# One of two row-exchange DMAs moved from SyncE's queue to ScalarE's, in the first chunk of the second layer

## Chip, cores and metric

The kernel runs on the 8 cores of one Trainium2 chip, all with the same program and with different data. The metric is the device time in microseconds (us) of the slowest core, as the median of several executions.

## What is computed

A sequence batch x of shape (4, 1024, 128) is normalised to xn and goes through two branches, whose outputs are added to x: a grouped-query attention block with windows of 32 (with its own feed-forward part), and a two-layer transformer with local attention in windows of 64. The change lies in the second branch, in its layer 1. Cut to what matters there:

```python
for l in range(2):                       # layer l
    h = shift_token(x)
    q, k, v = split(h @ wqkv[l], 3)      # 8 heads of 64 features each
    q = l2norm(q) * q_scale[l];  k = l2norm(k) * k_scale[l]
    # rotary_xpos
    q = q * cos * scale + rotate_half(q) * sin * scale
    k = k * cos / scale + rotate_half(k) * sin / scale
    x = x + local_attention(q, k, v) @ wo[l]
    h = layernorm(shift_token(x))
    a, g = split(h @ w1[l] + b1[l], 2)
    x = x + (a * gelu(g)) @ w2[l] + b2[l]
```

## The kernel before

Each core owns half a sequence and computes 640 places of it (516 of its own and those that its windows look back on). The places are worked in two chunks: chunk 0 (places 64 to 383 here, 320 columns) and chunk 1 (256 columns). Features lie on the 128 partitions.

For each layer and chunk, queries and keys are made in 8 tiles, k = 0 to 7. A tile goes this way:

- TensorE makes the product (`query_key`, L516) in one of four rotating PSUM banks.
- ScalarE, in `raw_tile(l, c, k)`, copies it times the learned scale into the first half of the buffer `both` (L1098, the raw copy), and then writes its square to `sq` (L1102). The square also gives the bank back to TensorE and feeds the sums of squares (`sum_squares`, L552).
- Rotating a vector needs each feature's partner. The features are laid out so that partners stand on neighbouring partitions, 2i and 2i + 1. So the partner's rows are fetched by DMA, from SBUF to SBUF: even rows of the second half of `both` from the odd rows of the first, and odd rows from the even ones. Two tiles (an even k and the odd one after it) make a pair, and a pair is exchanged together by two DMAs of 160 KB each in chunk 0, `r = 0` (even rows) and `r = 1` (odd rows). Both are issued by SyncE (L426), which waits for the pair's second raw copy (`raw_rdy`).
- VectorE waits for both DMAs (`rot_rdy`), multiplies the pair and its exchanged rows with the tables (`times_tables`, L1362), and adds the halves into `qk` (`rotated`, L1373). That also frees the pair's place in `both`, which has room for four pairs.

In layer 1, chunk 0, tiles 0 and 1 are made ahead, during the feed-forward part of layer 0; tiles 2 to 7 follow, and then the eight tiles of chunk 1. I call chunk 0's pairs A (k = 0, 1), B (2, 3), C (4, 5) and D (6, 7). Engines work through their instructions in program order. TensorE puts the output product of the grouped branch (`a_output`, L880) between the products of tile 3 and tile 4 and another behind tile 7. VectorE's order there is: tables A, tables B, rotated A, `group_output(0)` (L1572), tables C, rotated B, `floor_sums(0)` (L1590), tables D, rotated C, and so on. `floor_sums` needs the sums of squares of all eight tiles of the chunk.

Of the kernel before, what the change touches and what calls it, by code (L numbers as in the profile page):

```python
# [81 lines left out]
RAWS, SQUARES = 8, 8  # L82
# [10 lines left out]
def qk_use(l, c, k):  # L93

    if c:
        return USE0[f"mix{l}{k}"]
    if l:
        return USE0["ahead"] + k if k < AHEAD else USE0[f"qk{l}{c}"] + k - AHEAD
    return USE0[f"qk{l}{c}"] + k


def qk_tile(k):

    return (k + 4) % B_QK


def values_use(l, t):
    return USE0[f"val{l}{t}"]
# [23 lines left out]
def width(s):  # L132
    return s.stop - s.start
# [7 lines left out]
def gc(c):  # L141

    return from_place(c, START)


def fc(l, c):

    return gc(c) if l == LAYERS - 1 else qc(c)
# [7 lines left out]
def bc(l, c, k):  # L156

    return from_place(c, 0 if l == 0 and k < 4 else Q0)
# [35 lines left out]
def program(nc, x, first, group, turns, fold, late, wb, tabs, cbf, out):  # L194
    ctx = ExitStack()
    with ctx:
        def sb(name, shape, dt=F32):
            return ctx.enter_context(nc.sbuf_tensor(name, shape, dt))

        def sem(name):  # L200
            return ctx.enter_context(nc.semaphore(name))
# [22 lines left out]
        def doubled(mask, windows, repeat):  # L224
# [49 lines left out]
        both = sb("both", [P, RAWS // 2, 2, 2, CH])  # L274
# [36 lines left out]
        raw_rdy, prod_rdy, sum_rdy, turned = (sem(n) for n in (  # L311
            "raw_copied", "rotary_products", "group_sums_rotated", "rows_rotated"))
# [3 lines left out]
        rot_rdy = [sem(f"rows_exchanged{s}") for s in range(RAWS // 2)]  # L316
# [37 lines left out]
        def taken(eng, i):  # L354

            eng.wait_ge(drained[i % RING], i // RING + 1)
# [6 lines left out]
        def pair(br, c, k):  # L363

            return c * 2 + k if br < 0 else 4 + br * 16 + c * 8 + k
# [8 lines left out]
        def on(l, t):  # L374

            return l * TILES + t
# [28 lines left out]
        with nc.Block() as block:  # L405

            @block.sync
            def _(sp):
                for c, tt in enumerate(CHUNK_TILES):
                    sp.dma_start(x_tok[:, tt[0]:tt[-1] + 1, :], x[:, tt[0]:tt[-1] + 1, :]).then_inc(x_in[c], 16)  # L410
                sp.dma_start(group_s[:, :], group).then_inc(group_in, 16)
                sp.wait_ge(group_in, 16)
                for dst, src, signal in (
                        (cbf_s[:, :], cbf, mask_in), (wb_s[:, 0, :], wb[:, 0, :], wb0_in),
                        (tab_s[:, 0:4, :], tabs, tab_b_in), (fold_s[:, :], fold, fold_in),
                        (late_s[:, :], late, late_in), (wb_s[:, 1, :], wb[:, 1, :], wb1_in)):
                    sp.dma_start(dst, src).then_inc(signal, 16)


                for two in range(LAYERS * CHUNKS * B_QK // 2):  # L420
                    jb, slot = 2 * two, 2 * two % RAWS
                    l, c, k = jb // (CHUNKS * B_QK), jb // B_QK % CHUNKS, jb % B_QK
                    w = width(bc(l, c, k))
                    sp.wait_ge(raw_rdy, jb + 2)
                    for r in range(2):
                        sp.dma_start(both[r::2, slot // 2, 1, :, 0:w], both[1 - r::2, slot // 2, 0, :, 0:w])\  # L426
                          .then_inc(rot_rdy[slot // 2], 16)
                    if c == CHUNKS - 1 and k == B_QK - 2:
                        if l:
                            sp.wait_ge(win_heads, on(l, 0))  # L430
                        for cc, tt in enumerate(CHUNK_TILES):
                            t0, t1 = tt[0], tt[-1] + 1
                            for t in tt:
                                taken(sp, values_use(l, t))
                            u0, u1 = max(t0, 1), min(t1, TILES - 1)
                            sp.dma_start(vS[64:128, u0:t1, :], vB[0:64, u0:t1, :]).then_inc(v_shifted[cc], 16)
                            sp.dma_start(vS[0:64, t0 + 1:u1 + 1, :], vB[64:128, t0:u1, :]).then_inc(v_shifted[cc], 16)
                for c, tt in enumerate(CHUNK_TILES):
                    sp.wait_ge(out_rdy, c + 1)
                    t0, t1 = max(tt[0], 1), tt[-1] + 1  # L440
                    if c == 0:
                        sp.dma_start(out[0:P - START, :], x_tok[START:P, 0, :]).then_inc(out_done, 16)
                    sp.dma_start(out[t0 * P - START:t1 * P - START, :].rearrange("(t p) d -> p t d", p=P),
                                 x_tok[:, t0:t1, :]).then_inc(out_done, 16)
                sp.wait_ge(out_done, 16 * (CHUNKS + 1))
# [59 lines left out]
            def _(pe):  # L505
# [34 lines left out]
                def query_key(l, c, k):  # L540
                    o = qk_tile(k) * P
                    product(qk_use(l, c, k), [(wb_s[:, l, o:o + P], hT[:, bc(l, c, k)])])
# [368 lines left out]
                for l in range(LAYERS):  # L911
# [97 lines left out]
                    def mlp_output(c):  # L1009
                        pe.wait_ge(hidden_gated, (l * CHUNKS + c + 1) * 3)  # L1010
                        product(ffn_use(l, c), [(w2_s[0:w, l, f, :], oT[0:w, f, fc(l, c)]) for f, (_, w) in enumerate(HID_T)])
# [59 lines left out]
            def _(act):  # L1071
# [19 lines left out]
                def raw_tile(l, c, k):  # L1091

                    i, jb, w = qk_use(l, c, k), pair(l, c, k) - 4, width(bc(l, c, k))
                    act.wait_ge(mm_full, i + 1)
                    if jb >= RAWS:
                        act.wait_ge(turned, (jb - RAWS) // 2 + 1)
                    g = V_L + l * VL_N + VL_QS + qk_tile(k) // 4
                    act.activation(both[:, jb % RAWS // 2, 0, jb % 2, 0:w], bank[:, i % RING, 0:w], ACT.Identity,  # L1098
                                   scale=vec_s[:, g:g + 1]).then_inc(raw_rdy, 1)
                    if jb >= SQUARES:  # L1100
                        act.wait_ge(ss_done, (jb - SQUARES) // 4 + 1)
                    act.activation(sq[:, jb % SQUARES, 0:w], bank[:, i % RING, 0:w], ACT.Square).then_inc(drained[i % RING], 1)  # L1102

                def group_attention():
# [25 lines left out]
                    for n in range(A_PIECES + 2):  # L1130
                        if n < A_PIECES:
                            probs(n)
                        if n == 5:
                            rows(0)
                        if n == A_PIECES:
                            raw_tile(0, 0, 1)
                        if n == 8:
                            keep(0)
                        if n >= 2:
                            lay(n - 2)  # L1140
                        if n == A_PIECES - 1:
                            rows(1)
                            raw_tile(0, 0, 0)
                        if n == A_PIECES:
                            raw_tile(0, 0, 2)
# [108 lines left out]
                for half in range(2):  # L1254
                    r = slice(64 * half, 64 * half + 64)
# [5 lines left out]
                for l in range(LAYERS):  # L1261
# [15 lines left out]
                    if l == 0:  # L1277
                        for c in range(CHUNKS):
                            i, w = USE0["a_ln"] + c, width(gc(c))
# [37 lines left out]
                    w = width(fc(l, 1))  # L1317
# [19 lines left out]
            def _(dve):  # L1337
# [27 lines left out]
                def rotated(l, q):  # L1365

                    c, k = q * 2 // B_QK, q * 2 % B_QK
                    n, s = rows_pair(l, c, k), bc(l, c, k)
                    t, w = qk_tile(k), width(s)
                    if l and q == 0:  # L1370
                        dve.wait_ge(win_scored, on(l, 0))
                    dve.wait_ge(prod_rdy, n + 1)
                    dve.tensor_tensor(qk[:, t:t + 2, s], both[:, n % (RAWS // 2), 0, :, 0:w],  # L1373
                                      both[:, n % (RAWS // 2), 1, :, 0:w], ALU.add).then_inc(turned, 1)
# [518 lines left out]
```

## Time and profile before

| | us |
|---|---|
| median of 3 executions | 181.4 (181.18 to 181.54) |
| the profiled execution | 180.48 |
| its span on the slowest core (core 1) | 178.7 |
| spans of the eight cores | 177.1 to 178.7 |
| busy on the slowest core: TensorE, VectorE, ScalarE, GpSimd | 159.6, 125.1, 113.8, 20.4 |

The span runs from a core's first to its last instruction, so 1.8 us of the profiled execution's time lie around it. The granted TensorE clock is 1.000 on every core. Unless another core is named, times below are those of core 1, in us from the start of its span. A row of a timeline gives start, duration, engine, line, operation, what it writes and reads, and in brackets how long the engine sat idle before it and what ended that.

### The profile page before, as it was taken

To read this page: it belongs to the slowest core of one execution; us is meant where nothing else is said; L and a number is where in the kernel's file an instruction comes from. 1 tells how busy PE (TensorE), PEld (TensorE's weight loads), DVE (VectorE), ACT (ScalarE), POOL (GpSimd) and SP (SyncE) were. 2 spreads that over 40 slices of the span, in tenths; PEclk is the share of its full clock that TensorE was granted. 3 is DMA by queue.
4 is the path that set the end of the run, shared out by engine and by line. 5 is a ranking of instruction groups with operands and counts; after the bars stand their busy time and mean duration, and the time that the engine had idled before them with its cause. 6 is when DMAs were issued, how large, how long until landed. Compare 5 with 4: busy or idle time off the path is not lost.

```text
span 178.7 us, 4125 instructions; the slowest of 8 cores (177.1 to 178.7 us)
## 1 busy us (share of the span) xinstructions
PE 159.6 (89%) x1593; PEld 106.5 (60%) x1593; DVE 125.1 (70%) x272; ACT 113.8 (64%) x310; POOL 20.4 (11%) x32
## 2 busy tenths in 40 slices
PE   0599989999989999999899989988889988798992
PEld 0368667665555446567896658654224756686781
DVE  1847797437999958999626562879997899553353
ACT  2614766996585636989645688646551899945830
POOL 6024592000000000023100000000000022200000
PEclk9999999999999999999999999999999999999999
DMA  6499980025223071000000002332344000000002
GB/s 140 114 264 322 318 286 6 6 96 205 86 72 105 0 192 47 4 0 4 2 4 0 2 0 73 130 107 104 117 119 116 4 2 4 0 6 0 0 4 59
DMA packets 7039, 13.92 MB, mean 78 GB/s; under 512 B 848, under 2 KB 5332, under 8 KB 6636
## 3 DMA queue, kind: packets, MB, share of 16 engines
q1 hardware_dynamic: 6840, 13.50, 24.8%
q8 instruction: 13, 0.21, 0.5%
q10 hardware_dynamic: 180, 0.15, 0.3%
q14 instruction: 6, 0.05, 0.1%
HBM read 6.44 MB, written 0.26 MB: 38 GB/s over the span
## 4 chain that ended last, share of the span: by engine, by line
PE 51%; DVE 28%; ACT 9%; DMA 6%; issue 4%; SPq 1%; POOL 1%; ACTq 0%; DVEq 0%
PE bank L516 13%; DVE both L1362 6%; PE bank L1006 6%; PE bank L859 5%; DMA both<-both 4%; DVE qk L1373 4%; DVE negb L1453 3%; PE bank L804 3%; PE bank L763 3%; PE bank L780 3%; PE bank L510 2%; ACT a_prob L1172 2%; PE bank L634 2%; ACT both L1098 2%; DMA x_tok<-x 2%
## 5 line engine op out<-in xcount | busy, mean ns | idle before, releaser
L1362 DVE TENSOR_TENSOR both<-both,tab_s 128x1024 f32<-128x1024 f32 (+2 forms) x16 | 22.2, 1387 | 6.3 <-DMA both<-both 6.3
L1172 ACT ACTIVATE a_prob<-bank,negb,inv_norm 128x128 f32<-128x128 f32 x40 | 17.9, 471 | 8.3 <-DVE negb L1450 7.2
L1098 ACT ACTIVATE both<-bank,first_s 128x256 f32<-128x256 f32 (+2 forms) x32 | 16.4, 513 | 8.6 <-PE bank L516 4.4
L516 PE MATMUL bank<-hT,wb_s 128*128 128x256 f32 (+2 forms) x64 | 19.9, 426 | 1.1 <-DVE hT L1514 0.7
L502 POOL TENSOR_TENSOR a_prob<-a_prob,recb 128x512 f32<-128x512 f32 x6 | 6.2, 1039 | 120.0 <-DVE recb L1482 120.0
L516 PEld LDWEIGHTS bank<-hT,wb_s 128*128 128x128 f32 x64 | 11.0, 189 | 6.4 <-issue 1.7
L1102 ACT ACTIVATE sq<-bank 128x256 f32<-128x256 f32 (+2 forms) x32 | 13.5, 422 | 0.0
L780 PE MATMUL bank<-first_s,a_prob 128*128 128x128 f32 x72 | 11.2, 283 | 1.8 <-DVE a_prob L1470 1.2
L1179 ACT ACTIVATE a_prob<-bank,negb,inv_norm 128x128 f32<-128x128 f32 x32 | 12.8, 495 | 0.0
L1373 DVE TENSOR_TENSOR qk<-both 128x512 f32<-128x512 f32 (+2 forms) x16 | 12.3, 768 | 0.0
L1006 PE MATMUL bank<-hT,w_g 128*128 128x256 f32 (+5 forms) x48 | 12.1, 394 | 0.0
L510 PE MATMUL bank<-idle_s 128*128 128x512 bf16 (+2 forms) x41 | 11.2, 356 | 0.0
L763 PE MATMUL bank<-qk 64*64 64x128 f32 x288 | 11.0, 275 | 0.0
L763 PEld LDWEIGHTS bank<-qk 64*64 64x64 f32 x288 | 8.6, 132 | 3.9 <-issue 3.9
L516 PE MATMUL bank<-wb_s,hT 128*128 128x512 f32 x20 | 10.5, 624 | 0.0
L1453 DVE TENSOR_REDUCE negb<-bank 128x8 f32<-128x1024 f32 x8 | 9.7, 1218 | 1.0 <-PE bank L763 1.0
L1274 ACT ACTIVATE vB<-bank 128x512 f32<-128x512 f32 x10 | 5.9, 592 | 6.9 <-PE bank L516 6.8
L1006 PEld LDWEIGHTS bank<-hT,w_g 128*128 128x128 f32 (+1 forms) x48 | 8.5, 178 | 2.8 <-DVE hT L1502 0.3
L780 PEld LDWEIGHTS bank<-first_s,a_prob 128*128 128x128 f32 x72 | 7.7, 140 | 3.9 <-DVE a_prob L1470 1.9
L1694 DVE SCALAR_TENSOR_TENSOR oT<-bank,bias,sq 128x256 f32<-128x256 f32 (+5 forms) x12 | 5.8, 499 | 5.8 <-ACT sq L1314 5.7
L859 PE MATMUL bank<-oT,late_s 128*128 128x128 f32 (+2 forms) x64 | 9.2, 286 | 0.6 <-ACT oT L1198 0.6
L1198 ACT ACTIVATE oT<-bank 128x512 f32<-128x512 f32 (+1 forms) x10 | 5.9, 588 | 5.5 <-PE bank L804 5.5
(179 smaller groups left out, 341.3 us busy)
## 6 DMA issues: line engine op xcount, KB each, us to landing
both<-both SPq DMA_DIRECT2D x16, 128.0 KB, 2.1
both<-both SPq DMA_DIRECT2D x12, 160.0 KB, 2.2
wb_s<-wb SPq DMA_DIRECT2D x2, 768.0 KB, 12.7
tab_s<-tabs SPq DMA_DIRECT2D x1, 1280.0 KB, 10.4
late_s<-late SPq DMA_DIRECT2D x1, 1152.0 KB, 17.1
fold_s<-fold SPq DMA_DIRECT2D x1, 1098.0 KB, 14.3
vS<-vB SPq DMA_DIRECT2D x4, 256.0 KB, 3.1
both<-both SPq DMA_DIRECT2D x4, 192.0 KB, 2.8
```

Of the source, the lines that this page charges most:

```text
L510: pe.matmul(free, idle_s[:, 0:P], idle_s[:, 0:free.shape[1]], start=True, stop=True, skip_group_check=True)
L516: mm = pe.matmul(bank[0:m, i % RING, 0:n], lhs, rhs, start=(q == 0), stop=(q == len(parts) - 1))
L763: mm = pe.matmul(o, qk[r, h, q0:q0 + 64], qk[r, 4 + h, q0 - B_WIN:q0 + 64], start=False, stop=(h == 3), skip_group_check=True)
L780: mm = pe.transpose(turn_bank[g][:, h * P:(h + 1) * P], prob[:, t % 2, g, h, :], ident_s[:, :])
L859: mm = pe.matmul(dst[:, a - s.start:z - s.start], wob_s[:, l, f, :], oT[:, f, a:z], start=(f == 0), stop=(f == 3), skip_group_check=True)
L1006: pe.matmul(bank[0:w, hidden_place(l, c, f, part), 0:width(fc(l, c))], w1_g[:, l, o:o + w], hT[:, fc(l, c)], start=True, stop=True).then_i ...
L1098: act.activation(both[:, jb % RAWS // 2, 0, jb % 2, 0:w], bank[:, i % RING, 0:w], ACT.Identity, scale=vec_s[:, g:g + 1]).then_inc(raw_rdy, 1)
L1102: act.activation(sq[:, jb % SQUARES, 0:w], bank[:, i % RING, 0:w], ACT.Square).then_inc(drained[i % RING], 1)
L1172: ins = act.activation(prob[:, t % 2, 0, h, :], s_bank[t % 2][:, 0, h * P:(h + 1) * P], ACT.Exp, bias=negb[:, t % 2, 0, h:h + 1], scale=scale,
L1362: dve.tensor_tensor(z, z, tab_s[:, r:r + 2, s].unsqueeze(2).to_broadcast([P, 2, 2, w]), ALU.mult).then_inc(prod_rdy, 1)
L1373: dve.tensor_tensor(qk[:, t:t + 2, s], both[:, n % (RAWS // 2), 0, :, 0:w], both[:, n % (RAWS // 2), 1, :, 0:w], ALU.add).then_inc(turned, 1)
L1453: link(dve.tensor_reduce(b_, s_bank[t % 2].rearrange("p g (h k) -> p g h k", h=4), AX_X, ALU.max, negate=True))
```

## The change

In layer 1, chunk 0, SyncE issues only the even rows' DMA of each of the four pairs. The odd rows' DMA is issued by ScalarE in `raw_tile`, behind the raw copy of the odd tile and a wait for that copy's own signal, and ahead of the tile's square. Everything else, the DMAs' sizes too, stays.

```diff
+def odd_rows_by_act(l, c, k):
+
+    return l == 1 and c == 0
...
                     sp.wait_ge(raw_rdy, jb + 2)
-                    for r in range(2):
+                    for r in range(1 if odd_rows_by_act(l, c, k) else 2):
                         sp.dma_start(both[r::2, slot // 2, 1, :, 0:w], both[1 - r::2, slot // 2, 0, :, 0:w])\
                           .then_inc(rot_rdy[slot // 2], 16)
...
                     act.activation(both[:, jb % RAWS // 2, 0, jb % 2, 0:w], bank[:, i % RING, 0:w], ACT.Identity,
                                    scale=vec_s[:, g:g + 1]).then_inc(raw_rdy, 1)
+                    if k % 2 and odd_rows_by_act(l, c, k):
+                        act.wait_ge(raw_rdy, jb + 1)
+                        n = jb % RAWS // 2
+                        act.dma_start(both[1::2, n, 1, :, 0:w], both[0::2, n, 0, :, 0:w]).then_inc(rot_rdy[n], 16)
                     if jb >= SQUARES:
                         act.wait_ge(ss_done, (jb - SQUARES) // 4 + 1)
                     act.activation(sq[:, jb % SQUARES, 0:w], bank[:, i % RING, 0:w], ACT.Square).then_inc(drained[i % RING], 1)
```

## Rows read from the trace of the kernel before

**Rows 1.** The page's first line: the span of the slowest core.

```profile
span 178.7 us, 4125 instructions; the slowest of 8 cores (177.1 to 178.7 us)
```

**Rows 2.** Chain that ended last, core 1, 113 to 134 us: start, duration, what.

```profile
113.48 0.54 ACT both L1098
...
114.03 0.59 SPq L426
...
114.67 3.30 DMA both<-both
...
117.99 1.49 DVE both L1362
...
133.36 0.19 DVE rsp L1616
```

**Rows 3.** Timeline of VectorE: core 1, then core 0 (two rows).

```profile
117.99 1.49 DVE L1362 TENSOR_TENSOR both<-both,tab_s 128x1280 f32<-128x1280 f32 x1 [1.33 <-DMA both<-both]
...
114.37 1.49 DVE L1362 TENSOR_TENSOR both<-both,tab_s 128x1280 f32<-128x1280 f32 x1 [1.87 <-DMA both<-both]
...
116.91 1.48 DVE L1362 TENSOR_TENSOR both<-both,tab_s 128x1280 f32<-128x1280 f32 x1
```

**Rows 4.** SyncE's exchange issues one by one: pair A's first, then pair C's two.

```profile
L426 SPq DMA_DIRECT2D both<-both x1: 633/633/633, 109.1 to 109.1; - x1
...
DMA to landing us min/median/max: 2.2/2.2/2.2
...
L426 SPq DMA_DIRECT2D both<-both x2: 593/594/594, 114.0 to 114.7; - x2
...
DMA to landing us min/median/max: 2.6/2.9/3.3
```

**Rows 5.** Stretches of core 1: busy us, DMA share, GB/s (last two columns).

```profile
110.30:110.90 0.60, 0.60 (x5) 0.51 (x3) 0.17 (x1) 0.60 (x3) 0.00 (x0) 1.00 0.72 265
110.90:111.10 0.20, 0.20 (x2) 0.19 (x1) 0.00 (x0) 0.20 (x2) 0.00 (x0) 1.00 0.16 58
111.10:111.70 0.60, 0.60 (x4) 0.52 (x3) 0.00 (x0) 0.41 (x2) 0.00 (x0) 1.00 0.72 263
...
116.50:117.10 0.60, 0.60 (x4) 0.39 (x3) 0.16 (x1) 0.00 (x0) 0.00 (x0) 1.00 0.06 11
```

**Rows 6.** A stretch of core 1 with no exchange; pair C's issues on core 2.

```profile
147.90:148.00 0.10, 0.10 (x4) 0.02 (x3) 0.08 (x1) 0.10 (x1) 0.00 (x0) 1.00 0.82 164
...
L426 SPq DMA_DIRECT2D both<-both x2: 594/1104/1615, 112.6 to 113.3; - x2
...
DMA to landing us min/median/max: 3.2/3.2/3.3
```

**Rows 7.** Timeline of ScalarE's queue: its second load at the start of the kernel.

```profile
1.17 0.67 ACTq L1073 DMA_DIRECT2D turns_s<-turns  x1
```

**Rows 8.** Timeline of ScalarE, core 1, 108 to 121 us.

```profile
108.99 0.45 ACT L1102 ACTIVATE sq<-bank 128x320 f32<-128x320 f32 x1
109.90 0.53 ACT L1098 ACTIVATE both<-bank,first_s 128x320 f32<-128x320 f32 x1 [0.47 <-PE bank L516]
...
112.73 0.53 ACT L1098 ACTIVATE both<-bank,first_s 128x320 f32<-128x320 f32 x1 [1.23 <-PE bank L516]
...
114.68 0.53 ACT L1098 ACTIVATE both<-bank,first_s 128x320 f32<-128x320 f32 x1 [0.35 <-PE bank L516]
...
115.43 0.53 ACT L1098 ACTIVATE both<-bank,first_s 128x320 f32<-128x320 f32 x1
115.84 0.45 ACT L1102 ACTIVATE sq<-bank 128x320 f32<-128x320 f32 x1
117.38 0.48 ACT L1098 ACTIVATE both<-bank,first_s 128x256 f32<-128x256 f32 x1 [1.09 <-PE bank L516]
...
120.31 0.47 ACT L1098 ACTIVATE both<-bank,first_s 128x256 f32<-128x256 f32 x1 [0.88 <-DVE qk L1373]
```

**Rows 9.** Timeline of TensorE, core 1: sums of squares of tiles 4 to 7.

```profile
117.27 0.74 PE L552 MATMUL bank<-sq,fold_s 128*32 128x320 f32 x8
```

## Prediction

> **What bounds the kernel now.** I read the cores' spans first. The slowest core's span is 178.7 us [rows 1], and the profiled execution took 180.48 us, so 1.78 us lie around the span. The median of the runs shown is 181.4, which is 0.92 above the profiled execution. I take differences from the trace and put them on the median.
>
> Then I read the chain that ended last around the change [rows 2]. Up to pair C it runs ScalarE raw copy (ends at 114.02), SyncE's first issue (114.03), SyncE's second issue (114.67), its transfer, and VectorE's multiplication at 117.99. From there to 133.36 the chain is VectorE's own work almost without a gap. So what sets the end here is the moment at which VectorE starts on pair C: whatever comes earlier there comes earlier at 133.5, as long as nothing else is late behind it.
>
> VectorE's timeline says what it waits for [rows 3]. It sat idle for 1.33 us before pair C at 117.99, so it was free at 116.66. That is all that can be won at this place.
>
> The issues one by one say why pair C is late [rows 4]. Pair A's first DMA landed 2.2 us after its issue began. Of pair C the first landed 2.6 us after 114.03, at 116.6, and the second 3.3 us after 114.67, at 117.97. An undisturbed second would have landed at 116.87.
>
> The stretches show where the extra 1.1 us come from [rows 5]. For pair A the 16 DMA engines are busy in two blocks: 0.72 x 0.60 = 0.43 us of all engines for the first transfer, a weak stretch of 0.2 us (share 0.16), and 0.43 us for the second. Behind pair C there is a stretch of 0.6 us with a share of 0.06, which is about one engine of 16: one engine works something off while 15 have finished, and the landing waits for it. A lone burst at 147.9 [rows 6] is what that engine most likely had in front: 164 GB/s x 0.1 us = 16 KB, and 0.82 x 0.1 x 16 = 1.3 engine-us. That reads as one packet of 16 KB that holds one engine for 1.3 us. The Trainium skill (Runtime: NRT & Kernel Launch, Instruction fetch mechanics) says that a sequencer refills its instructions in blocks of 16 KiB by a DMA queue of its own; the trace agrees in the 16 KB of the burst, and doesn't show whose it was.
>
> Other cores have the same delay elsewhere. On core 2 it meets pair C's first transfer, and SyncE's second issue is stretched to 1.6 us [rows 6]. On core 0 it meets pair B, whose multiplication waited 1.87 us and began at 114.37; pair C's follows without a wait at 116.91 [rows 3]. That is 2.54 us after B's, VectorE's own work between the two.
>
> **The change, part by part.**
>
> *SyncE's queue.* Four issues go away. SyncE had nothing else to do there; its next issue waits for ScalarE. Worth nothing by itself.
>
> *The second transfer starts earlier.* ScalarE can issue the odd rows when its copy is done, at the moment when SyncE issues the even rows. The second issue moves forward by 114.67 - 114.03 = 0.64 us [rows 2]. The transfer doesn't move forward by as much. Both transfers use the same 16 engines, and one alone keeps them full for 0.43 us [rows 5]. If the second has to be moved behind or between the first's packets, the pair lands 0.43 us after a lone transfer, where it landed 0.64 us after it: a gain of 0.64 - 0.43 = 0.21 us. That is the weak 0.2 us between the two blocks of pair A, closed. If the engines could carry both at once, the gain would be 0.64 us. I take 0.21, because the rows show the engines near their full share inside a block. The Trainium skill (DMA: Bandwidth & Descriptors, Issuing engines are not separate DMA queues) says that DMAs of different issuing engines run on the same 16 DMA engines and interleave, and that only the sequencer's issue time is saved. By its first half the gain is 0.21, by its second half read alone 0.64; no row of this trace shows exchanges from two queues at once.
>
> *ScalarE is held up by each issue.* No row shows ScalarE issuing this DMA. Its load at the start held its queue for 0.67 us [rows 7]; SyncE's exchanges took 0.59 to 0.63 us [rows 4], and 1.6 us when stretched [rows 6]. I take 0.62, with 0.6 and 1.6 as bounds. A square started 0.41 us after its raw copy (115.84 after 115.43 [rows 8]), overlapping it, and the next raw copy 0.34 us after the square (115.43 is 0.75 after 114.68). Now it starts after the copy (0.53), the issue (0.62) and some 0.04 of hand-over, 1.19 after it: each odd tile's square is 0.78 us later. What stands behind it, pair by pair [rows 8]:
>
> - Pair A. The square of tile 1 moves from 108.99 to 109.77. The next raw copy can follow 0.34 us later, at 110.11 instead of 109.90, so pair B is issued 0.21 us later. With the 0.21 won, B lands as before.
> - Pair B. Raw copy 3 starts at 110.11 + 0.75 = 110.86, its square at 112.05, and that ends at 112.5. Raw copy 4 waits for TensorE until 112.73, and raw copy 5 begins at 113.48 [rows 2], so pair C's issue doesn't move. This cover is what keeps the gain whole: without it C would lose the 0.2 us too.
> - Pair C. Square 5 starts at 113.48 + 1.19 = 114.67, raw copy 6 at 115.01 instead of 114.68, raw copy 7 at 115.76 instead of 115.43. Pair D's issue is 0.33 us late, at 115.76 + 0.55 = 116.31, and it lands 2.2 + 0.43 later, at 118.9. VectorE wants it only after pair C's multiplication and its other work there, 2.5 us after 117.99 by the spacing of rows 3, so some 1.6 us of cover.
> - Pair D. Square 7 starts at 115.76 + 1.19 = 116.95 and ends at 117.40. The sums of squares of tiles 4 to 7 run from 117.27 to 118.01 and take tile 7 last [rows 9], so TensorE is hardly held up. Raw copy 8 waits for TensorE until 117.38 anyway.
>
> ScalarE's cost is therefore zero, covered by its waits for TensorE (0.47, 1.23, 0.35 and 1.09 us in [rows 8]). If the issue took 1.6 us each time, raw copy 6 would start 1.3 us late and square 7 another 1.8 late (ends near 119.4), TensorE and raw copy 9 would move by over 1 us, and the first waits of chunk 1 would be hit: raw copy 10 has 0.88 us of idle time to give [rows 8]. So the price begins at about 1.5 us an issue, and at 1.6 I put it at 0.1 to 0.5 us.
>
> *What the gain does later.* VectorE starts C at 117.78 instead of 117.99, and all that follows to 133.5 is its own work. Chunk 1's raw copies from tile 10 on wait for VectorE (0.88 us [rows 8]), so they move along. Sum: -0.21 from the start of C, 0 from ScalarE, 0 from SyncE: 178.7 - 0.2 = 178.5 for the span, 180.3 for that execution, **181.2 us** on the median.
>
> On a core where the delay meets pair B, B's landing decides. It is issued 0.21 us later and takes 0.21 less, so such a core gains about nothing. The slowest core of the profile is of the other kind, and the cores behind it are close (177.1 to 178.7 [rows 1]), which also caps what core 1's gain can bring.
>
> **Rivals.**
>
> *More is won (22%).* The transfers overlap fully (0.64), or the pair is through the engine before the 16 KB packet. In the latter case C would land near 114.03 + 2.2 + 0.43 = 116.66, when VectorE comes free: up to 1.33 us. For it: the packet met the tail of pair C's first transfer (2.6 for 2.2) and the whole of its second. Against: every one of the three cores quoted has the delay on one pair or another, and all must escape it. I price it at 0.5 to 1.0 us, 180.4 to 180.9.
>
> *The transfer's earlier start is hidden (14%).* The 16 KB packet sets the landing by itself; whatever was queued behind it waits till it is done, and on core-0-like cores B's later issue eats the rest. Time 181.4. For it: on core 2 SyncE's second issue was itself held up by 1.0 us, so an earlier one would be held up the same.
>
> *Slower (18%).* Two queues' packets of 1.28 KB alternate on the engines and each transfer gets slower. The pair lands later than before once moving both takes more than 0.43 + 0.64 = 1.07 us, where two blocks take 0.86; that is 24% more. At twice the time, 1.72 us, C starts 0.65 us later: 182.0. For it: on core 2 the queue backed up behind one busy engine, and on ScalarE the same back-up would hold compute. Against: the even rows' transfer alone runs at full share.
>
> **How the numbers follow.** My forecast, a gain of about 0.2, has 46%; its own range is 181.0 to 181.4. A measurement of this kernel can tell 0.2%, which is 0.36 us, from no change. So most of the forecast (38 of 46) counts as the same, and 8 as faster. Faster: 22 + 8 = 30%. Same: 38 + 14 = 52%. Slower: 18%. The range reaches to 180.5, which takes in the full overlap (180.8) and most of the escape, and to 181.9, short of the doubled transfer. That leaves out some 6% below and 10% above.
>
> **What would show it.** ScalarE's queue has four exchange issues of about 0.6 us, each starting within 0.05 us of SyncE's. The DMA stretches of pair A have one block of about 0.9 us instead of two with a weak 0.2 us between. Pair A's multiplication begins about 0.2 us sooner after raw copy 0 than before, pair C's likewise. Raw copy 2 comes 0.2 us later, raw copies 6 and 7 0.3 us later. VectorE has no new wait between C and the end of chunk 1. I am wrong if an issue on ScalarE takes well over 0.7 us, if the pair's two transfers need over 1.07 us, or if the 16 KB packet falls elsewhere than on B or C.

## The result and the profile after

| | before | changed |
|---|---|---|
| median of 19 executions each, us | 181.72 | 181.16 |
| ratio, 95% interval | | 0.9968 (0.9953 to 0.9983) |
| the profiled execution, its span, us | 180.48, 178.7 | 181.16, 179.4 |

The change made the kernel faster by 0.32%, 0.58 us (0.31 to 0.85). I had forecast 0.2 us, with 181.2 as the time. In some executions the cores of one die ran at a lower clock; ratios leave these out, and on two of the chips they were so many that e1, e2, e3 and e8 have no ratio and e4's compares with such executions alone. For these five I go by a distance inside the trace.

That distance is from the start of raw copy 0 (layer 1, chunk 0) to the start of VectorE's tables C, **"C"** below. What follows C to the end of the span took 60.7 us before, and 60.7 to 61.0 after, so an earlier C is an earlier end, less 0.3 us at most. On core 1 before, raw copy 0 is the line below and tables C starts at 117.99 [rows 3].

```profile
107.84 0.53 ACT L1098 ACTIVATE both<-bank,first_s 128x320 f32<-128x320 f32 x1
```

One profile gives eight cores, so eight values of C. The last column counts the cores on which a packet of 16 KB on one of the engines held a pair up; it is TensorE's next block of instructions, as e5 and the runs with it show below.

| | C on the 8 cores, us | mean | pair B (in two cases A) hit by the packet |
|---|---|---|---|
| before | 10.05 10.15 10.03 10.36 10.11 10.31 10.26 10.10 | 10.17 | B on 4 of 8 |
| changed | 9.32 10.49 10.73 10.53 8.91 9.13 10.17 8.86 | 9.77 | 0 |
| changed, again (e11) | 10.64 10.17 10.20 9.87 9.95 8.84 8.88 9.89 | 9.80 | 0 |
| e1, pair A alone | 9.75 9.76 10.48 10.48 9.69 10.15 10.10 10.26 | 10.08 | B on 1 |
| e2, pair B alone | 10.44 10.30 10.41 10.43 10.06 10.36 10.34 9.83 | 10.27 | 0 |
| e3, pair C alone | 10.10 10.51 10.24 9.87 10.61 10.26 10.04 9.98 | 10.20 | B on 2 |
| e8, pairs A and B | 10.43 10.38 10.29 10.91 10.34 9.91 10.03 10.81 | 10.39 | 0 |
| e5, before + 12 matmuls | 10.16 10.01 9.85 10.07 9.91 10.04 10.15 10.15 | 10.04 | A on 8 |
| e12, the same again | 10.19 9.98 10.34 10.25 10.00 10.33 10.15 10.05 | 10.16 | A on 8 |
| e9, changed + 12 | 8.87 8.87 9.25 9.10 9.00 8.91 8.87 8.95 | 8.98 | 0 |

The page of the changed kernel shows that the bytes moved to the second queue: before, the exchanges were on q1 alone (13.50 MB there, 0.15 MB on q10). The 13 packets of q8, "instruction", make 0.21 MB, 16 KB each; the line is the same before.

```profile
q1 hardware_dynamic: 6264, 12.84, 24.2%
q10 hardware_dynamic: 756, 0.81, 1.3%
q8 instruction: 13, 0.21, 0.5%
```

The issues one by one, core 3 (L1108 is ScalarE's, L431 SyncE's): pair A's, then pair C's. They answer to [rows 4].

```profile
L1108 ACTq DMA_DIRECT2D both<-both x1: 692/692/692, 109.4 to 109.4; - x1
DMA to landing us min/median/max: 2.6/2.6/2.6
...
L431 SPq DMA_DIRECT2D both<-both x1: 632/632/632, 109.4 to 109.4; - x1
DMA to landing us min/median/max: 2.2/2.2/2.2
...
L1108 ACTq DMA_DIRECT2D both<-both x1: 632/632/632, 114.3 to 114.3; - x1
DMA to landing us min/median/max: 4.3/4.3/4.3
```

Both issues begin together. The odd rows land 2.6 us after that, where they used to land some 0.64 + 2.2 = 2.84 after the first issue: 0.24 won by these rounded numbers. VectorE's tables A say it more finely: they begin 3.90 to 3.95 us after raw copy 0 on the eight cores, where they began at 4.14 to 4.20, so 0.25 earlier. The stretch between the two blocks, weak in [rows 5], is full on core 3:

```profile
110.40:110.90 0.50, 0.50 (x3) 0.38 (x2) 0.29 (x2) 0.50 (x3) 0.00 (x0) 1.00 0.48 182
110.90:111.10 0.20, 0.20 (x2) 0.19 (x1) 0.00 (x0) 0.20 (x2) 0.00 (x0) 1.00 1.06 384
111.10:111.70 0.60, 0.60 (x4) 0.51 (x4) 0.00 (x0) 0.60 (x2) 0.00 (x0) 1.00 0.74 267
```

ScalarE's timeline on core 3 shows the price of an issue: the square starts 1.30 us after its raw copy, not 0.41, and the next raw copy 2.37 us after raw copy 0, where it was 2.06 (109.90 [rows 8] less 107.84, on core 1).

```profile
108.81 0.53 ACT L1103 ACTIVATE both<-bank,first_s 128x320 f32<-128x320 f32 x1
109.37 0.69 ACTq L1108 DMA_DIRECT2D both<-both  x1
110.11 0.44 ACT L1111 ACTIVATE sq<-bank 128x320 f32<-128x320 f32 x1 [0.77 <-ACT both L1103]
110.44 0.52 ACT L1103 ACTIVATE both<-bank,first_s 128x320 f32<-128x320 f32 x1
```

VectorE's tables A, B and C on core 3, then B and C on core 7 (raw copy 0 at 108.07 and 107.53):

```profile
112.01 1.49 DVE L1371 TENSOR_TENSOR both<-both,tab_s 128x1280 f32<-128x1280 f32 x1 [1.30 <-DMA both<-both]
114.39 1.49 DVE L1371 TENSOR_TENSOR both<-both,tab_s 128x1280 f32<-128x1280 f32 x1 [0.89 <-DMA both<-both]
118.60 1.49 DVE L1371 TENSOR_TENSOR both<-both,tab_s 128x1280 f32<-128x1280 f32 x1 [1.59 <-DMA both<-both]
...
113.84 1.49 DVE L1371 TENSOR_TENSOR both<-both,tab_s 128x1280 f32<-128x1280 f32 x1 [0.87 <-DMA both<-both]
116.39 1.49 DVE L1371 TENSOR_TENSOR both<-both,tab_s 128x1280 f32<-128x1280 f32 x1
```

On core 7 C waits for nothing: it is bound by VectorE. On core 3 it waits 1.59 us, longer than any core did before. The reason is in the stretches of core 3:

```profile
115.05:115.10 0.05, 0.05 (x2) 0.05 (x1) 0.05 (x1) 0.05 (x1) 0.00 (x0) 1.00 2.17 328
...
116.60:117.60 1.00, 1.00 (x8) 0.62 (x9) 0.41 (x2) 0.32 (x1) 0.00 (x0) 1.00 0.05 8
```

328 GB/s x 0.05 us is the 16 KB packet, booked where it starts (0.35 us before pair C's data), with 2.17 x 0.05 x 16 = 1.7 us of one engine. Then comes one engine's tail, 116.6 to 117.6. Each core has one such packet in this part of the program, in both kernels. Before, it began 4.6 to 5.1 us after raw copy 0 on four cores (inside pair B) and 6.7 to 7.5 on the other four (ahead of or in C). In the changed kernel's profile it began at 5.8 to 6.0 on five cores, behind B and in the gap before C, and at 6.7 to 7.0 on three. How long the packet holds its engine counts as well. In that gap packets of 0.9 and 1.2 us cost nothing (cores 4 and 7, C at 8.9), one of 1.4 us cost 0.2 (core 5), and one of 2.8 us still reached C (core 1, 10.49). On each of the six cores where C waited for an exchange, tables C began 1.78 to 1.87 us after the packet's end (core 3: some 115.1 + 1.7 = 116.8, and 118.60): what C waits for there is the end of the packet and what its engine then has left to move.

### The profile page after: what moved, and what is told of

Same layout as the page of the kernel before. It is cut to its first block, busy times and chain, and to the rows that moved or that the text cites. A ratio compares the mean times of both kernels' runs of the same rounds, so it can differ in the third digit from the quotient of the medians.

```text
span 179.4 us, 4125 instructions; the slowest of 8 cores (176.9 to 179.4 us)
## 1 busy us (share of the span) xinstructions
PE 160.4 (89%) x1593; PEld 106.9 (60%) x1593; DVE 125.1 (70%) x272; ACT 114.0 (64%) x310; POOL 20.4 (11%) x32
## 4 chain that ended last, share of the span: by engine, by line
PE 51%; DVE 28%; ACT 9%; DMA 6%; issue 4%; POOL 1%; SPq 0%; ACTq 0%; DVEq 0%
PE bank L521 13%; DVE both L1371 6%; PE bank L1011 6%; PE bank L864 5%; DMA both<-both 4%; DVE qk L1382 4%; DVE negb L1462 3%; PE bank L809 3%; PE bank L768 3%; PE bank L785 3%; PE bank L515 2%; ACT a_prob L1181 2%; PE bank L639 2%; ACT both L1103 2%; DMA x_tok<-x 2%
```

## Experiments

### e1, e2, e3: which pair carries the gain

The edit is the condition in `odd_rows_by_act`, one pair at a time:

```diff
-    return l == 1 and c == 0
+    return l == 1 and c == 0 and k < 2          # e1; e2: 2 <= k < 4; e3: 4 <= k < 6
```

> ScalarE issues the odd rows of pair A alone; B, C and D are issued by SyncE as before. Theory 1 (a 16 KB packet that comes while B is on the engines waits behind both transfers when they come from two queues): B is issued by SyncE alone here, so the packet can still part B's two transfers; tables C starts 10.0 to 10.4 us after raw copy 0 on all cores as before, and the time is within 0.1% of before. Theory 2 (the packet misses B only because B comes 0.3 us later): pair A's hold on ScalarE makes B 0.3 us late here too, so B is spared, tables C starts at 8.9 to 9.4 us on about half the cores, and the time falls by about 0.3%.

> ScalarE issues the odd rows of pair B alone, which comes at its old time because pair A does not hold ScalarE. Theory 1: B's multiplication is never late by a packet (starts 6.0 to 6.3 us after raw copy 0 on all cores), tables C starts near 9.1 us on about half the cores, and the time falls by 0.2 to 0.3%. Theory 2: B is hit on about half the cores as before (multiplication at 7.5 to 7.8), and the time is within 0.1% of before.

> ScalarE issues the odd rows of pair C alone. The prediction's own step (C lands 0.2 us sooner): tables C starts 0.2 us earlier where B was not hit, and the time falls by 0.1%. If the gain came from B, cores with B hit keep their start of tables C at 10.1 to 10.4 and the time does not move by more than 0.1%.

Measured: no single pair gives it (the table: means of 10.08, 10.27 and 10.20 against 10.17). None of the three has a ratio, so what I expected of the times is untested. In e1 neither expectation came: C lay at 9.69 to 10.48, and nowhere at 9.4 or less. But the parts tell things apart. In e1 B is issued 0.3 us late from one queue, and on core 2 the packet starts with B's data, so that B waits 2.55 us; on the other seven it comes later. In e2 B comes on time from two queues and waits 0.3 us on all eight cores. All on core 2: tables B of e1, then tables B and tables C of e2.

```profile
114.77 1.49 DVE L1371 TENSOR_TENSOR both<-both,tab_s 128x1280 f32<-128x1280 f32 x1 [2.55 <-DMA both<-both]
```

```profile
112.74 1.49 DVE L1371 TENSOR_TENSOR both<-both,tab_s 128x1280 f32<-128x1280 f32 x1 [0.33 <-DMA both<-both]
117.16 1.49 DVE L1371 TENSOR_TENSOR both<-both,tab_s 128x1280 f32<-128x1280 f32 x1 [1.80 <-DMA both<-both]
```

So B is spared in e2 as theory 1 said, and yet its gain did not come: on seven of the eight cores the packet began at 6.9, close before C, and C waited 1.2 to 1.8 us. On the eighth (core 1) it began at 5.5, at the end of B's data, and held its engine for 2.8 us, so that C waited 1.7. My expectation of 9.1 on half the cores was wrong. On e3's cores where B was spared, C lay at 9.87 to 10.51: the 0.25 us earlier landing is inside the packet's scatter.

### e8: pairs A and B together

```diff
+    return l == 1 and c == 0 and k < 4
```

> ScalarE issues the odd rows of pairs A and B alone. Pair A's hold makes B 0.3 us late and B comes from two queues, as in the changed kernel, while C is issued by SyncE alone. If these two together put the packet into the gap behind B: packet at 5.8 to 6.0 on about half of the cores, tables C there at 9.1, and 0.2 to 0.3% under before. If pair C's own two queues are needed too: tables C at 10.0 to 10.5 on all cores.

Measured: B spared on all eight cores, C at 9.91 to 10.91, mean 10.39. B late by 0.3 us and from two queues is not enough for the gain. Here the packet began at 6.8 to 7.0 on most cores. Eight cores of one execution may not show how often it falls into the gap behind B, so I don't conclude that pair C's own queues matter.

### e5, e6, e7, e12: whose packet it is, and what its place is worth

```diff
                 pe.wait_ge(idle_set, 1)
+                for _ in range(12):             # e6 and e7: 30
+                    pe.matmul(head_bank[0][:, 0:1], idle_s[:, 0:P], idle_s[:, 0:1], start=True, stop=True, skip_group_check=True)
```

> The kernel before with 12 extra one-column matmuls (24 instructions) in TensorE's idle time at the start. If the 16 KB packet is TensorE's instruction fetch, its place moves with TensorE's program: 24 instructions at about 10 a microsecond bring it some 2.4 us forward, from 4.6 to 7.4 us after raw copy 0 to about 2.2 to 5.0, where it meets pairs A and B; no gain or a small one (tables C at 9.0 to 10.4). If it is another engine's, or set by time, nothing moves: packet at 4.6 to 7.4, tables C at 10.0 to 10.4.

> The kernel before with 12 matmuls at the start once more, since its first ratio had an interval of 1.5%: tables C at 9.8 to 10.2 on every core, each with pair A hit; the time 0 to 0.7% under before. If the first result was the chip's state and not the kernel: within 0.2% of before.

> The kernel before with 30 extra one-column matmuls (60 instructions) at the start. If the packet is TensorE's fetch: it comes some 6 us forward, before the exchanges of layer 1 begin, tables C starts near 9.0 us after raw copy 0 on every core instead of 10.2, and the time falls by 0.5 to 0.6% without any change of queue. If it is not: nothing moves, same time as before.

> The changed kernel with the same 30 matmuls at the start. If the packet is TensorE's fetch and is moved ahead of the exchanges: tables C at 8.85 on every core, bound by VectorE and not by an exchange; 0.1% under the kernel before with 30 matmuls, 0.6 to 0.7% under before. If the queue change itself were the gain, this would equal the changed kernel (0.3% under before).

The packet is TensorE's: only TensorE's program was changed, and the packet moved on all cores. With 12 matmuls it went from 4.6 to 7.5 forward to 2.6 to 3.5, and with 30 it was off B and C: C at 9.02 on four cores of e6 and up to 9.45 on the others, 8.86 to 9.03 in e7. (It met pair A instead on some: on seven cores of e7 it began at 1.9 to 2.1, just before A's data, and tables A waited 2.1 to 2.4 us; VectorE had made that up by C.) That is 1.1 us less than before (10.17 to 9.11) with no change of queue. The Trainium skill (Runtime: NRT & Kernel Launch, Instruction fetch mechanics) says that each sequencer fetches its instructions in 16 KiB blocks by its own DMA queue while it runs; these runs agree, since 24 instructions moved the packet by some 2 to 4 us.

e5 on core 3: the end of SyncE's second issue for pair A (109.69 + 0.63 = 110.32), and the stretches. The packet starts at 110.35 to 110.40, just behind that end, while the first transfer's data is beginning.

```profile
109.69 0.63 SPq L426 DMA_DIRECT2D both<-both  x1
...
110.30:110.35 0.05, 0.05 (x2) 0.02 (x2) 0.05 (x1) 0.05 (x2) 0.00 (x0) 1.00 0.67 256
110.35:110.40 0.05, 0.05 (x2) 0.05 (x1) 0.01 (x1) 0.05 (x1) 0.00 (x0) 1.00 2.77 584
```

And its VectorE timeline: a wait of 3.49 us for A (A and B are then multiplied in one go).

```profile
113.85 2.89 DVE L1364 TENSOR_TENSOR both<-both,tab_s 128x1280 f32<-128x1280 f32 x2 [3.49 <-DMA both<-both]
```

The times: e5 0.9931 (0.9857 to 1.0005), e12 0.9962 (0.9919 to 1.0005): not clear of no change. e6 has 1.0113 (0.9751 to 1.0476), which tells nothing either way, and e7 1.0161 (1.0053 to 1.0269): it lost more at the start than it won here, where I had expected a gain for both. Raw copy 0 came at 109 to 114 us instead of 106.4 to 107.8. The granted clock tells part of it; e6, core 0, then core 4:

```profile
20.00:35.00 15.00, 13.63 (x164) 9.44 (x156) 8.78 (x15) 6.05 (x12) 6.18 (x5) 0.66 0.48 158
...
20.00:35.00 15.00, 13.71 (x225) 9.73 (x225) 11.52 (x20) 10.04 (x20) 5.92 (x4) 1.00 0.52 175
```

Core 0 spent about two thirds of these 15 us at the lower of its two levels (1.2 GHz; 0.66 on average) and got through 164 matmuls instead of 225. Core 0 reached raw copy 0 at 113.5, core 4 at 109.0. What made the clock fall there I did not try.

### e9, e10, e11: the same packet against two queues

> The changed kernel with the 12 one-column matmuls at the start, which brought the 16 KB packet to between pairs A and B in the kernel before (there pair A was hit and tables C began at 9.85 to 10.16 us after raw copy 0). If the changed queue keeps the packet out of a pair that is on the engines: the packet goes into the gap behind A (from 3.65 us on), A and B are spared on most cores, tables C at 8.9 to 9.1, and the time is 0.4 to 0.6% under the changed kernel. If two queues give no such cover and only the packet's moment counts: A is hit as in the kernel before with 12, tables C at 9.8 to 10.1, and the time is within 0.2% of that kernel's.

> The changed kernel with 6 matmuls (12 instructions) at the start: the packet comes 1.2 us before its place in the changed kernel, from 5.8 to 7.0 us after raw copy 0 to about 4.6 to 5.8, so it falls on or just behind B. With cover from two queues: packet just behind B at 5.8 to 6.0 on nearly all cores, tables C at 8.9 to 9.4 on most, 0.2 to 0.4% under the changed kernel. Without it: B is hit on about half the cores.

> The changed kernel once more, for eight more cores' packets and as the measure for the others on this chip. By the theory of the packet's place: packets at 5.8 to 6.0 or 6.7 to 7.0 after raw copy 0, no B hit, tables C at 8.9 to 9.4 on about half the cores and 10.2 to 10.7 on the others, 0.3% under before. If instead the gain is the earlier landing alone: tables C at 9.9 to 10.2 on all.

e9 differs from e5 and e12 in the queue of the odd rows alone, with the same 12 matmuls, so this is the clean pair. Tile 1's square gives its bank back later in e9, which could have held up TensorE and with it the fetch of its instructions, but it didn't: TensorE was at the same place in both. Below, four matmuls of a product and those of `a_output` start 1.33 and 2.4 us after raw copy 0, on core 3 of e5 (raw copy 0 at 107.72) as on core 2 of e9 (106.86); the second of these is 2.40 to 2.41 us on all 24 cores of e5, e12 and e9.

```profile
109.05 1.24 PE L516 MATMUL bank<-hT,wb_s 128*128 128x320 f32 x4
110.12 1.92 PE L880 MATMUL bank<-apart_s,late_s 128*128 128x260 f32 x8
...
108.19 1.24 PE L521 MATMUL bank<-hT,wb_s 128*128 128x320 f32 x4
109.27 1.92 PE L885 MATMUL bank<-apart_s,late_s 128*128 128x260 f32 x8
```

In e5 and e12 the packet starts 2.6 to 2.7 us after raw copy 0 on 13 of 16 cores and at 3.4 to 3.5 on three, and pair A is late on all 16. On the 13 that is 0.0 to 0.1 us behind the end of SyncE's second issue (2.6), not in the gap between the two transfers' data (near 3.1). In e9 both issues end at 2.0, and yet the packet never starts before 3.4, at the end of A's data, and A is late on none. Core 2 of e9, the stretches with the packet and with the time behind it, when nothing else moves:

```profile
110.45:110.50 0.05, 0.05 (x2) 0.05 (x1) 0.00 (x0) 0.05 (x1) 0.00 (x0) 1.00 1.68 328
110.50:111.75 1.25, 1.25 (x7) 1.00 (x6) 0.98 (x1) 0.44 (x2) 0.00 (x0) 1.00 0.00 0
```

Tables A and B on the same core:

```profile
110.77 1.49 DVE L1373 TENSOR_TENSOR both<-both,tab_s 128x1280 f32<-128x1280 f32 x1 [1.27 <-DMA both<-both]
113.56 1.49 DVE L1373 TENSOR_TENSOR both<-both,tab_s 128x1280 f32<-128x1280 f32 x1 [1.30 <-DMA both<-both]
```

This is the worst of e9's cores: B waits 1.30 us, where B waited 0.88 on core 1. C is at 8.87 to 9.25 on all eight, as expected. The whole time is 0.9951 of before (0.9907 to 0.9995), median 181.29, no better than the changed kernel on that chip (e11: 0.9956, 0.9920 to 0.9992). Its ten executions that the ratio takes fall in two groups, 179.45 to 179.74 (five) and 181.29 to 181.70 (five). In the profiled one, 181.70, core 0 had a granted clock of 0.69 between 20 and 30 us and raw copy 0 at 110.11, while the other seven cores had it at 105.98 to 108.35. With the clock up, this is the fastest version here, 1% under before; it isn't reliably so.

e10 was expected to put the packet just behind B. It came 3.6 to 3.8 us after raw copy 0, just behind A, on seven cores (4.2 on the eighth) and held its engine up to 2.4 us, so B waited 1.28 to 2.33 us on seven of them: C at 9.04 to 10.26, mean 9.60. I had the packet's move 1 to 2 us too small: 12 instructions brought it to where 24 do in e9. So its place doesn't follow the count step by step. The time is 0.9959 (0.9940 to 0.9979), not told apart from e11's or e9's.

### e4: chunk 1 too

```diff
+    return l == 1
```

> ScalarE issues the odd rows of all eight pairs of layer 1, chunk 1 too. Chunk 1's exchanges are hidden behind VectorE before, but ScalarE has little idle time there (raw copies wait for VectorE 0.4 to 1.2 us) and each issue holds it 0.7 us. If the hold is covered: the same time as the changed kernel, 0.3% under before. If the hold is not covered: VectorE gets waits for exchanges in chunk 1 and the time is 0.1 to 0.5% over the changed kernel. I expect the second at 0.2%.

Up to C this is the changed kernel, with C at 8.85 to 10.21. Behind C the hold isn't covered: C to the end took 61.6 to 62.4 us on the cores with the clock up, against 60.7 to 61.0, so 0.6 to 1.8 us lost, more than I expected. The fastest execution took 182.57 us, where on the same chip e1 had one of 180.89 and e3 one of 181.55. Core 3 of e4, VectorE at pair 7 and at the second chunk's norms: the last squares come late, and with them the sums, `inv_norm` and the norms.

```profile
125.97 1.23 DVE L1371 TENSOR_TENSOR both<-both,tab_s 128x1024 f32<-128x1024 f32 x1 [0.22 <-DMA both<-both]
...
131.24 0.19 DVE L1611 TENSOR_TENSOR nw<-inv_norm 128x32 f32<-128x32 f32 x1 [0.89 <-ACT inv_norm L1172]
```

## Why the prediction was right or wrong

- **The time, 181.2 forecast and 181.16 measured.** That they meet is partly luck. I counted 0.2 us down from 181.4, the median of three executions; over 19 the kernel before has 181.72, and the gain was 0.58.
- **Both transfers on the same 16 engines, 0.21 us won, not 0.64.** Right: 0.25, in one block, and the second transfer lands 0.4 us behind the first (2.6 and 2.2). The Trainium skill (DMA: Bandwidth & Descriptors, Issuing engines are not separate DMA queues) says that DMAs of different issuing engines run on the same 16 DMA engines and interleave; the trace agrees, with these 0.4 us.
- **ScalarE's hold.** Right in kind, small in size. The issue took 0.61 to 0.69 us (0.62 taken; once 0.77, for pair D on core 2), the square came 1.30 after its raw copy (1.19), raw copy 2 0.32 us later (0.21), raw copies 6 and 7 0.35 to 0.38 (0.33). Pair B, where nothing hit it, was multiplied 0.1 us later (6.3 after raw copy 0, not 6.2), where I had it unmoved. The cover held: e3 alone moves raw copy 6 by 0.4 us, and raw copy 8 stays at 9.54.
- **Nothing new behind C.** Nearly: where C came at 8.9, VectorE met a new wait of 0.15 to 0.25 us at chunk 1's first pair (C to the end 60.9 to 61.0).
- **"VectorE starts C at 117.78 instead of 117.99."** This is the step that failed. I kept the 16 KB packet where it was and moved everything by 0.21. In fact C moved by 0.4 us on the mean of 16 cores (10.17 to 9.79), from 1.3 earlier than the mean before to 0.6 later. So this term, put at 0.21 for every core, was really a spread that hangs on where the packet falls and how long it lasts. And "a core where the delay meets pair B gains about nothing" had no case: B was hit on none of the 16.
- **The rival "more is won"** named the escape and priced it at 0.5 to 1.0 us. The gain of 0.58 falls in its range, while my forecast's own (181.0 to 181.4 from 181.4, so at most 0.4) reaches only the lower part of the measured interval (0.31 to 0.85). I gave it 22% because "all must escape": but six of 16 did (C under 9.4), while others came later than before, and a median over executions takes part of that.
- **Against 0.58 us measured, C gives 0.4.** On the chip of e11 the mean span of all cores at nearly the full clock (0.98 and more) fell from 178.73 to 178.14, 0.59 us. With a scatter of C of 0.7 us per core, 16 cores give the mean to some 0.3. So 0.4 and 0.58 don't contradict each other, and a second source isn't excluded.

What stays open: why the packet waits until the end of a pair that comes from two queues. e9 against e5 and e12 shows that it does when the pair's data is on its way, with TensorE at the same place; e7 shows that it doesn't when the packet comes before the data. With one queue it mostly started as SyncE's second issue ended, and not in the gap between the two transfers, so the closed gap isn't the likely reason; whether it is the order in which an engine serves its queues, or the issue that no longer ends at that moment, no run here separates. Open too are what stretches the packet (0.9 to 2.8 us of one engine) and why e8, with pairs A and B as in the changed kernel, had it behind B on one core of eight, where the changed kernel had it there on ten of 16.

## What to carry to other kernels

A wait for a DMA that is a microsecond longer than its neighbours', on different instances on different cores, may be another queue's traffic: look for a short peak and a one-engine tail in the DMA share before pricing a change of the issue. Two issues one after the other on a queue cost the gap between their transfers (0.25 us here); in these runs another queue's packet also began as the second issue ended, and held the pair back by 1.3 to 2.2 us. Issue from a compute engine only where that engine waits for something else: four issues were covered in chunk 0 and cost up to 1.8 us in chunk 1.

## What the runs showed of the hardware

- A 16 KB packet of instructions held one DMA engine for 0.9 to 2.8 us and delayed a pair of 160 KB transfers that need all 16 by up to 2.2 us (e12, pair A). Its place hangs on TensorE's count of instructions: 24 more at the very start moved it by 2 to 4 us a hundred microseconds later. In the changed kernel 12 more moved it as far as 24.
- Where a pair was issued on one queue, the packet started 0.0 to 0.1 us behind the end of the second issue on 13 of 16 cores (e5, e12). Where it was issued on two, at the end of the pair's data on eight of eight (e9).
- A DMA issue held ScalarE for 0.61 to 0.69 us, once 0.77, and its next instruction started 0.89 us later than without it.
- With 30 one-column matmuls at the start (0.96 us), cores 0, 3 and 5 of e6 had a granted clock of 0.66 between 20 and 35 us. Core 0 reached raw copy 0 4.5 us after core 4, which was at full clock. That the matmuls are the cause isn't shown.
